# A two-stage MoE kernel: the router's operand in one piece, ranks in five matmuls, and three instruction orders per engine

## The diff under test

`w_rs` holds both parts of an expert column group side by side, so that a matmul with the tokens' high part takes 16 columns (both weight parts) and one with their low part takes 8. VectorE adds the two 8-column results with a reduction; the factor 1/64 moves into ScalarE's exponential. The flags get a fifth block of zeros; one matmul with the strict triangle and four with all-ones over shifted blocks make all ranks and the total. The PSUM banks of the stages are dealt out anew; scores, the second projection of the feed-forward part and the output projection move to the end of the tick before. The order of `tick` changes on all engines, and `fill_tick` and `drain_tick` are new, with orders and waits of their own.

```diff
-def pipeline(eng, count, depth, tick, first, start=0, step=2, slot=None):
+def pipeline(eng, count, depth, tick, first, fill=None, drain=None, start=0, step=2, slot=None):
     for u in range(start, start + first):
-        tick(Group(eng, u))
+        (fill or tick)(Group(eng, u))
...
     for u in range(start + count, start + count + depth - 1):
-        tick(Group(eng, u))
+        (drain or tick)(Group(eng, u))
...
-        w_rs = sb("w_rs", [P, 2, KC, E], F16)
+        w_rs = sb("w_rs", [P, KC, 2, E], F16)
-        picked = sb("picked", [P, T, 2, E], F16)
+        picked = sb("picked", [P, T + 1, 2, E], F16)
+            pool.memset(picked[:, T], 0.0)
...
-                    dve.tensor_scalar(lg[:, :, :], D1[:, 0:512][:, 0:T * E].rearrange("p (j e) -> p j e", e=E), 1 / WS, None, ALU.mult).then_inc(top_step, 1)
+                    dve.tensor_reduce(lg[:, :, :], D3[:, 0:512][:, 0:T * 2 * E].rearrange("p (j a e) -> p j e a", j=T, a=2), AX_X, ALU.add).then_inc(top_step, 1)
...
             def logits(bank):
                 for j in range(T):
-                    n = 0
-                    for a, b in PARTS:
+                    for b in range(2):
                         for c in range(KC):
-                            last = pe.matmul(bank[:, j * E:(j + 1) * E], t_v[:, b, c, j], w_rs[:, a, c],
-                                             start=(n == 0), stop=(n == len(PARTS) * KC - 1))
-                            n += 1
+                            last = pe.matmul(bank[:, j * 2 * E:(j * 2 + 2 - b) * E], t_v[:, b, c, j],
+                                             w_rs[:, c, 0:2 - b].rearrange("p a e -> p (a e)"),
+                                             start=(b == 0 and c == 0), stop=(b == 1 and c == KC - 1))
...
             def ranks(bank):
-                for j in range(T):
-                    for i in range(j + 1):
-                        pe.matmul(bank[:, j * 2 * E:(j + 1) * 2 * E],
-                                  ones_h[:, :] if i < j else before_h[:, :], picked[:, i],
-                                  start=(i == 0), stop=(i == j))
-                for i in range(T):
-                    last = pe.matmul(bank[:, T * 2 * E:(T + 1) * 2 * E], ones_h[:, :], picked[:, i],
-                                     start=(i == 0), stop=(i == T - 1))
+                F, flags = 2 * E, picked[:, :, :, :].rearrange("p j k e -> p (j k e)")
+                pe.matmul(bank[:, 0:(T + 1) * F], before_h[:, :], flags, start=True, stop=False)
+                for i in range(1, T + 1):
+                    last = pe.matmul(bank[:, i * F:(T + 1) * F], ones_h[:, :], flags[:, 0:(T + 1 - i) * F],
+                                     start=False, stop=(i == T))
```

More of the change, by code:

```diff
@@ L290, in build_program @@
         piece_loaded = sem("piece_loaded")
+        piece_hi = sem("piece_hi")
         piece_lo = sem("piece_lo")
@@ L328, in build_program @@
         v_done = sem("v_done")
+        v_ready = sem("v_ready")
         sc_done = [sem(f"sc_done{i}") for i in range(2)]
-        exp_done = [sem(f"exp_done{i}") for i in range(2)]
+        exp_done = {i: sem(f"exp_done{i}") for i in (0,)}
         rinv_ready = [sem(f"rinv_ready{i}") for i in range(2)]
@@ L334, in build_program @@
         pT_ready = [sem(f"pT_ready{i}") for i in range(2)]
-        pv_done = {i: sem(f"pv_done{i}") for i in (1,)}
-        oT_ready = {i: sem(f"oT_ready{i}") for i in (1,)}
+        pv_done = [sem(f"pv_done{i}") for i in range(2)]
+        oT_ready = [sem(f"oT_ready{i}") for i in range(2)]
         wo_done = sem("wo_done")
@@ L475, in _ @@
             sp.wait_ge(const_ready, 1)
-            pipeline(sp, NG, 8, tick, 10)
+            pipeline(sp, NG, 8, tick, 10, fill=fill_tick, drain=drain_tick)
             zeroed = NG + NG // 2
@@ L569, in scatter, with fill_tick @@
                         .then_inc(scattered[g.par()], 16)
[L571 to L577, removed]
[L578 to L584 removed]
+            def fill_tick(u):
+                m0, m4, m5, m6 = (u.back(k) for k in (0, 4, 5, 6))
+                if m6.active(NG):
+                    scatter(m6, 2)
+                if m4.active(NG):
+                    pool.wait_ge(xres_loaded, m4.n(1, 16))
+                    pool.tensor_tensor(x_res[:, :, :], x_res[:, :, :], rows[:, BE3].unsqueeze(1).to_broadcast([P, T, D]), ALU.add).then_inc(xres_ready, 1)
                 if m0.active(NG):
@@ L587, in tick, with drain_tick @@
                     normalise(0).then_inc(prob_ready[0], 1)
+                    pool.wait_ge(rinv_ready[1], m0.n(1))
+                    normalise(1).then_inc(prob_ready[1], 1)
+                if m6.active(NG):
+                    scatter(m6, 3)
+                if m5.active(NG):
+                    own_wait(pool, const_ready, (std_stored, m5.n(1)), (slot_ready, m5.n(1)))
+                    scatter(m5, 0)
+                    scatter(m5, 1)
+            def tick(u):
+                m0, m4, m5, m6 = (u.back(k) for k in (0, 4, 5, 6))
+                if m4.active(NG):
+                    pool.wait_ge(xres_loaded, m4.n(1, 16))
+                    pool.tensor_tensor(x_res[:, :, :], x_res[:, :, :], rows[:, BE3].unsqueeze(1).to_broadcast([P, T, D]), ALU.add).then_inc(xres_ready, 1)
+                if m0.active(NG):
+                    pool.wait_ge(rinv_ready[0], m0.n(1))
+                    normalise(0).then_inc(prob_ready[0], 1)
+                    pool.wait_ge(rinv_ready[1], m0.n(1))
+                    normalise(1).then_inc(prob_ready[1], 1)
                 if m6.active(NG):
                     scatter(m6, 2)
+                    scatter(m6, 3)
+                if m5.active(NG):
+                    own_wait(pool, const_ready, (std_stored, m5.n(1)), (weights_ready, m5.n(1)))
+                    scatter(m5, 0)
+                    scatter(m5, 1)
+            def drain_tick(u):
+                m4, m5, m6 = (u.back(k) for k in (4, 5, 6))
+                if m4.active(NG):
+                    pool.wait_ge(xres_loaded, m4.n(1, 16))
+                    pool.tensor_tensor(x_res[:, :, :], x_res[:, :, :], rows[:, BE3].unsqueeze(1).to_broadcast([P, T, D]), ALU.add).then_inc(xres_ready, 1)
+                if m6.active(NG):
+                    scatter(m6, 2)
+                    scatter(m6, 3)
+                if m5.active(NG):
+                    own_wait(pool, const_ready, (weights_ready, m5.n(1)))
+                    scatter(m5, 0)
+                    scatter(m5, 1)
             pool.wait_ge(w_loaded[1], 16 * 11)
-            pipeline(pool, NG, 8, tick, 10)
+            pipeline(pool, NG, 8, tick, 10, fill=fill_tick, drain=drain_tick)
             def moe_tick(u, k):
@@ L751, in _ @@
             act.wait_ge(lt_ready, 1)
-            pipeline(act, NG, 8, tick, 10)
+            pipeline(act, NG, 8, tick, 10, fill=fill_tick, drain=drain_tick)
             act.wait_ge(table_ready, 1)
@@ L954, in tick @@
+                if m3.active(NG):
+                    dve.tensor_scalar(nh[:, 2], mv[:, 2, :, 1], EPS, -0.5, ALU.add, ALU.mult)
+                if m7.active(NG):
+                    dve.tensor_copy(row_out[:, m7.par(), :, NEXT], slotf[:, :, 1]).then_inc(slot_ready, 1)
+            def tick(u):
+                m0, m1, m2, m3, m4, m6, m7, m9 = (u.back(k) for k in (0, 1, 2, 3, 4, 6, 7, 9))
+                if m0.active(NG, 1):
                     dve.wait_ge(x_loaded[m0.par()], m0.same_done(16))
@@ new lines, in tick @@
+                if m2.active(NG):
+                    dve.reciprocal(rinv[:, 1], rsum[:, 1]).then_inc(rinv_ready[1], 1)
+                if m7.active(NG):
+                    own_wait(dve, const_ready, (top_step, m7.n(0, 3, 1)))
+                    best().then_inc(top_step, 1)
+                    own_wait(dve, const_ready, (top_step, m7.n(0, 3, 2)))
+                    best_index().then_inc(top_step, 1)
+                if m3.active(NG):
+                    aggregate(2).then_inc(stats_step[2], 1)
@@ new lines, in ranks, with fill_tick @@
+                F, flags = 2 * E, picked[:, :, :, :].rearrange("p j k e -> p (j k e)")
[3 more added lines that the diff above has]
+                                     start=False, stop=(i == T))
+                return last
+            def fill_tick(u):
+                m0, m1, m2, m3, m5, m6, m7 = (u.back(k) for k in (0, 1, 2, 3, 5, 6, 7))
@@ new lines, in fill_tick @@
+                if m1.active(NG):
+                    pe.wait_ge(k_ready, m1.n(1))
+                    scores(D3, 0).then_inc(sc_done[0], 1)
+                    if m2.active(NG):
+                        pe.wait_ge(oT_ready[1], m2.n(1))
+                    scores(D2, 1).then_inc(sc_done[1], 1)
+                if m5.active(NG):
+                    project(D1, hid, w_f2, HC, BIAS_2).then_inc(f2_done, 1)
+                if m2.active(NG):
+                    if m0.active(NG):
+                        pe.wait_ge(whitened[1], m0.n(1))
+                    project(D0, oT, w_o, KC, BIAS_O).then_inc(wo_done, 1)
@@ new lines, in tick @@
```

(128 more changed lines are left out.)

1115 lines of the change are left out of this document (869 added, 246 removed).

## The program it belongs to

```python
x = x + gnn(layernorm(x), adj)       # 128 graphs of 128 nodes, 256 features
#   gnn: h = relu(layernorm((L_norm @ x) @ Wc)); x1 = h + x; 4-head masked attention over nodes
#        x2 = layernorm(x1 + o @ Wo); layernorm(x2 + gelu(x2 @ W1) @ W2)
tokens = layernorm(x)                # 16384 tokens
logits = tokens @ router_w.T         # 8 experts
probs = softmax(logits); rw, re = top_k(probs, 2); rw = rw / rw.sum()
for e in range(8):
    h = gelu(tokens @ w1[e] + b1[e]); y = h @ w2[e] + b2[e]
    out = out + combine[:, e:e+1] * y      # combine holds rw at the two chosen experts
x = x + out
```

## Baseline

| | us |
|---|---|
| median of 3 runs | 1889.01 (1886.35 to 1890.64) |
| profiled execution | 1889.58, span 1887.7 |
| TensorE busy | 1713.2 (91%) |
| VectorE busy | 1614.9 (86%) |
| ScalarE busy | 1450.0 (77%) |
| GpSimd busy | 817.8 (43%) |
| starts of the same piece of two neighbouring ticks in the loop | 652.13 and 689.60 |
| start of the graph product in the ticks 0, 1 and 2 | 52.15, 72.59, 99.85 |
| starts of the copy of `row_out` in the last ticks | 1250.88, 1274.30, 1296.53, 1318.01, 1339.61 |
| start of the last tick's scatter to `choice_rows` | 1364.92 |

### One profiled run, no edit

How to read it: one execution, slowest core, us unless ns; L and a number is a source line. 1 busy time by engine, 2 the same in 40 slices (tenths; PEclk the granted TensorE clock), 3 DMA queues, 4 the chain that set the end, 5 groups by cost and what they waited for, 6 DMA issues and landing times.

```text
span 1887.7 us, 45766 instructions
## 1 busy us (share of the span) xinstructions
PE 1713.2 (91%) x13212; PEld 1314.0 (70%) x13213; DVE 1614.9 (86%) x4918; ACT 1450.0 (77%) x3532; POOL 817.8 (43%) x665
## 2 busy tenths in 40 slices
PE   5578999999999999999999999987089999899996
PEld 3466777777777777777777777664067787777775
DVE  4457799999999999999999999876668888788886
ACT  1267889988988898889888988866178898666664
POOL 0010214353334333443444344445546666666665
PEclk9889999999999999999999999998589999999998
DMA  5212234543444344444444443434555555577774
GB/s 130 48 40 59 59 69 110 127 102 92 112 119 103 95 115 113 103 102 112 110 105 105 109 109 89 92 89 115 143 143 176 173 171 162 154 225 229 231 232 120
DMA packets 349754, 231.00 MB, mean 122 GB/s; under 512 B 221291, under 2 KB 332909, under 8 KB 349552
## 3 DMA queue, kind: packets, MB, share of 16 engines
q1 hardware_dynamic: 323568, 162.54, 36.4%
q0 software_dynamic: 26112, 67.55, 10.2%
HBM read 99.49 MB, written 84.38 MB: 97 GB/s over the span
## 4 chain that ended last, share of the span: by engine, by line
PE 55%; DVE 27%; issue 8%; ACT 5%; DMA 2%; POOL 1%; DVEq 0%; SPq 0%; ACTq 0%; POOLq 0%
PE D L1543 10%; PE D L1349 10%; PE D L1525 10%; PE D L1359 9%; DVE st L819 6%; DVE oneh L937 3%; PE D L1511 3%; PE D L1387 3%; PE D L1402 3%; DVE shifts L1053 3%; PE D L1374 2%; DMA tT<-tr 2%; DVE xps L922 2%; DVE hb L1031 2%; DVE mv L825 1%
## 5 line engine op out<-in xcount | busy, mean ns | idle before, releaser
L560 POOL TENSOR_TENSOR prob<-prob,rinv 128x1024 f32<-128x1024 f32 x64 | 131.5, 2055 | 609.2 <-DVE rinv L1047 570.5
L566 POOL DMA_INDIRECT choice_rows<-row_out,slot_now x256 | 284.5, 1111 | 244.5 <-DVE row_out L1181 181.2
L1543 PE MATMUL D<-m_w,prob 128*128 x1728 | 222.4, 276 | 17.9 <-issue 13.5
L1349 PE MATMUL D<-w_f,hid 128*128 128x256 f32 x1024 | 228.6, 382 | 0.0
L1349 PEld LDWEIGHTS D<-w_f,hid 128*128 128x128 f32 x1024 | 196.5, 192 | 30.6 <-issue 0.6
L1543 PEld LDWEIGHTS D<-m_w,prob 128*128 128x128 f16 x1728 | 157.2, 98 | 78.0 <-issue 50.3
L601 POOL DMA_INDIRECT partial_sums<-x,idx x144 | 162.6, 1129 | 101.8 <-DVE x L1271 63.8
L623 ACT ACTIVATE prob<-prob,nmx 128x128 f32<-128x128 f32 x512 | 197.6, 393 | 4.8 <-DVE nmx L972 4.7
L601 POOL DMA_INDIRECT out_dram<-x,idx x144 | 160.0, 1111 | 89.9 <-DVE x L1271 49.3
L771 ACT ACTIVATE prob<-D,m_b 128x256 f16<-128x256 f32 x288 | 121.0, 471 | 92.1 <-PE D L1525 90.7
L1359 PE MATMUL D<-x2s,w_f 128*128 128x512 f16 x768 | 179.0, 384 | 4.4 <-DMA x2s<-x2r 4.4
(11 more groups left out here) (279 smaller groups left out, 4279.8 us busy)
## 6 DMA issues: line engine op xcount, KB each, us to landing
x_in<-in_x_dram SPq DMA_DIRECT2D x32, 512.0 KB, 5.2
x_res<-in_x_dram SPq DMA_DIRECT2D x32, 512.0 KB, 4.7
row_out<-choice_rows SPq DMA_DIRECT2D x36, 260.0 KB, 2.8
row_out<-choice_rows SPq DMA_DIRECT2D x36, 258.0 KB, 3.2
x<-choice_rows SPq DMA_DIRECT2D x18, 260.0 KB, 2.9
x<-choice_rows SPq DMA_DIRECT2D x18, 258.0 KB, 2.8
hb<-partial_sums SPq DMA_DIRECT2D x18, 256.0 KB
yb<-partial_sums SPq DMA_DIRECT2D x18, 256.0 KB
```

What stands on the lines that cost most here:

```text
L560: return pool.tensor_tensor(prob[:, jj], prob[:, jj], rinv[:, jj].unsqueeze(2).to_broadcast([P, 8, P]), ALU.mult)
L566: pool.indirect_dma_start(out=slots[k], in_=row_out[:, g.par(), j, FROM[k]:FROM[k] + WIDTH[k]], in_offset=None, out_offset=bass.IndirectOf ...
L1349: last = pe.matmul(bank[:, j * D:(j + 1) * D], lhs[:, c, j * P:(j + 1) * P], w[:, c], start=False, stop=(j % 2 == 1 and c == chunks - 1))
L1543: last = pe.matmul(D2[:, b.par() * 512 + j * D:b.par() * 512 + (j + 1) * D], hS[:, b.par(), p, c, j * P:(j + 1) * P], m_w[:, 1, a, ds(e * ...
```

## Expected

The prediction took TensorE and VectorE to bound the loop at once. It subtracted 39 us (loop 19, fill 10, drain 10) from 1889 us to reach 1850 us, with a range of 1822 to 1882 us.

## Timing with the edit

Slower: a run takes 3.8% more time than it did.

The changed kernel takes 1958.82 us (median of 4 runs, 1957.56 to 1959.67) against 1887.68 us for the kernel before, a ratio of 1.0381 (95% interval 1.0369 to 1.0393). It is 71 us slower. The forecast was 1850 us.

A forecast was written before the change was run, and what follows sets the result against it.

The forecast's parts named there:

- The tick of the loop: In the loop, each tick would take 36.7 us, 0.75 us less over about 25 full ticks, 19 us in all.
- VectorE's 36.4 us of work: In the loop, VectorE's work per tick stays the same, and its 36.4 us become the floor.
- Fewer router matmuls: In each loop tick, dropping 8 of 24 logits matmuls saves TensorE 0.25 us, and 9 of 14 rank matmuls 0.64 us.
- The fill: In the first six ticks, which have gaps on all engines, their own order should give about 10 us.
- The drain: In the last seven ticks, moving projections and shifts across the tick border saves 1 to 2 us each, 10 us.
- The expert part: The kernel's expert part, some 528 us, would be untouched.
- The way to the other side: Added bank handovers grow each loop tick 0.8 us, 20 us in all, against 5 won at ends: 1904 us; slower: 0.11.

## Review

### Why the prediction was wrong

The main cause, outright: the new order of the loop leaves VectorE just the time that its instructions need, and none for the time that it loses beside GpSimd. TensorE's attention scores release VectorE, and 19.4 to 19.6 us later TensorE asks for the bank in which the router's logits lie. VectorE needs 19.4 us to have read them with GpSimd's arithmetic cut away, and 22.3 us with it, because a 0.69 us instruction takes 2.84 us and a four-element one 0.93 us while GpSimd adds and scales. TensorE waits about 2.6 us a tick, and runs the matmuls behind the wait at a granted clock of 0.62, another 1.7 us. With GpSimd's three arithmetic operations of a loop tick (one addition, two softmax scalings) cut to one column the changed kernel went from 1958.8 to 1866.1 us; the kernel before went from 1887.2 to 1875.4 us under the same cut. So the stalls are old, 3.8 us in a tick read in the kernel before and 3.5 us in one of the changed kernel (2.9 of them ahead of the read), and the room for them is what the change took away: in the kernel before TensorE asks for the flags of the ranks 28.5 us behind the scores, VectorE has them at 28.8 us with its stalls, and the wait is 0.29 us; in the changed kernel, with the cut, TensorE asks for them 22.9 us behind the scores.

Point by point:

- **The tick of the loop would fall from 37.47 to 36.7 us.** This step failed. It rose to 41.12 us, 77 us over 21 ticks. The forecast compared busy times (36.3 us of TensorE with fewer router matmuls, 36.4 of VectorE) and took the larger as a floor that the new order would nearly reach. What sets the tick is a closed way over both engines: scores, VectorE's stretch behind them, TensorE's stretch to the next scores. After the change VectorE is busy only 87 of 100 us and still late each tick.
- **VectorE's 36.4 us of work are a floor.** They were not all work. Some 3.8 us of them, in the tick read, were instructions held up by GpSimd (the two one-hot instructions 2.45 us in place of 0.34, one `shifts` 1.86 in place of 0.15). With GpSimd's arithmetic cut away in the kernel before, VectorE was busy 88.6 of 100 us at a tick of 37.0 us, 32.8 us a tick. What a stall costs depends on what stands behind it. That the stalls were there could be read from the trace of the kernel before.
- **Fewer router matmuls save TensorE 0.9 us a tick.** The mechanism was right and the size wrong. With GpSimd's arithmetic cut TensorE is full in both kernels, and the old order's tick is 37.01 us and the new one's 36.68 us: 0.33 us. With the router's part alone on the kernel before the tick fell 0.18 us and the kernel took 1882.2 us. The forecast had divided the busy time of short overlapping matmuls by their count.
- **The fill, the first ticks with an order of their own, gives 10 us.** It cost 5.5 us. Its first six ticks took 175.9 us against 175.5, so they gained nothing; the other 5 us came in its last four, which are as full as the loop's. Five runs with the same fill and an edited loop took 322.8 to 327.6 us for it, against 324.5 before.
- **The drain, the last ticks that empty the pipeline, gives 10 us.** It gave 10.4 us.
- **The expert part is untouched.** It is, to within 4 us.
- **The way to the other side** (VectorE has no slack, and the new bank plan adds handovers) was named rightly, but with 0.8 us a tick and a small chance. It was 3.7 us: about 2.6 of waits and 1.7 of low clock, less the 0.33 us of matmuls saved and the 0.45 us that the stalls cost the kernel before (37.46 less 37.01), which leaves 0.1 us open. The stalls beside GpSimd and the fall of the clock stood nowhere in it.

Single repairs only passed the lateness on: with the logits read 5 us earlier TensorE waited for the flags (1941.9 us), with TensorE's rank matmuls also moved back to late in the tick it waited for ScalarE's copies of kT and v (1954.7 us). That fits a late engine better than one badly placed handover. Putting only GpSimd's addition behind its two scalings gave 1930.2 us; it left 2.94 us of waits a tick in two pieces and took away the low clock. The low clock is not needed for the loss: with the rank matmuls late and the logits' read left late most ticks had none, and the kernel took 1956.1 us. The router's new matmuls are no part of it either: put alone into the kernel before they gave 1882.2 us against 1887.0. Which of the moved pieces took the room was not separated, and a full order for the loop that leaves VectorE some 3 us of room was not tried.

### What to carry to other kernels

For a loop over several engines, take a trace, follow one handover around the loop and write down both stretches: what the one engine needs, and when the other asks. Where their sum is the period, a busy share says little, and an order with zero slack turns every stall into a wait. Before fixing such an order, take durations from where the instructions really stand: the same VectorE instruction is 0.7 us alone and 2.8 us beside a GpSimd operation, and such a stall shows as busy time, not as idle.

### What the runs showed of the hardware

- A VectorE instruction beside GpSimd's arithmetic is recorded as busy for the whole hold-up: 1.86 us for 128x4 elements against 0.15 us elsewhere. Not every one is held: beside the scaling in the changed kernel two batch-norm statistics took 0.71 us, and 0.72 with GpSimd's arithmetic cut.
- In the changed kernel TensorE's one wait of 2.2 to 2.9 us a tick came with a granted clock near 0.61 over the next 4.4 us in each of the 19 ticks between 420 and 1200 us, and with the logits read early behind most of its waits of 2.1 to 2.4 us. With GpSimd's order put back, waits of 1.55 and 1.39 us in the same tick came with a clock of 1.00 throughout, and so much the same idle time cost 1.7 us less.
- The length of the wait doesn't tell it: with the ranks late alone, a wait of 2.80 us for the same read was followed by twelve matmuls in 2.76 us, which is full speed, and so it was in 13 of 18 ticks; with the logits read early as well, the product behind a wait of 2.29 us took 2.78 us. What decides it stays open. The Trainium skill (TensorE: Matmul & The Clock Gate, "What's actually happening") says that the array's clock is throttled by default and that activity releases it; the traces agree in that the clock stayed at 1.00 in the settled loop of both kernels with the cut, where TensorE never waited, and that it fell behind idle time, though not behind each wait.
